# Convolutions of the delta heads read the projection from PSUM, and the heads' program order is replaced

## The edit

The raw copy goes, with its three tensors and its semaphore. VectorE's taps read PSUM, and PE waits for the last tap (semaphore "conv") of what was in a bank before it projects into it again. The four lists of ORDER are new; step names mean the same as before.

```diff
--- before.py
+++ after.py
@@ -1265,19 +1265,19 @@
 
 ORDER = {
     "PE": """
-        L.proj.2.0.0 X.ks.4 O.z128 L.proj.2.0.1 X.w.4 O.w.0 L.proj.2.1.0 X.s.4 O.s.0 S.v_turn.0 S.v_turn.1 L.proj.2.1.1 O.ks.1 L.pair.0 X.ks.5
-        L.pair.1 L.pair.2 O.w.1 X.w.5 S.k_turn.1 O.s.1 X.s.5 Y.o_turn S.y32 O.ks.2 X.ks.6 E.proj.0.0.0 E.proj.0.0.1 S.z32 X.w.6 O.w.2 S.gate.0
-        E.proj.0.1.0 X.pw.6 O.s.2 S.y64 L.k_turn.0 E.proj.0.1.1 S.gate.1 X.s.6 O.ks.3 S.z64 X.ks.7 O.w.3 Y.out X.w.7 E.proj.1.1.0 O.s.3 E.proj.1.1.1
-        S.y128 X.pw.7""",
+        L.pair.1 L.pair.2 O.w.1 E.proj.0.0.0 E.proj.0.0.1 X.ks.6 Y.o_turn O.s.1 S.k_turn.1 E.proj.0.1.0 X.w.6 E.proj.0.1.1 O.ks.2 S.y64 O.w.2 X.pw.6
+        X.s.6 O.s.2 S.z64 S.gate.0 O.ks.3 X.ks.7 S.gate.1 O.w.3 L.v_turn.0 X.w.7 S.y128 O.s.3 E.proj.1.1.0 E.proj.1.1.1 X.pw.7 O.ks.4 S.z128
+        L.k_turn.0 O.w.4 E.proj.2.0.0 O.s.4 L.v_turn.1 S.w.0 O.ks.5 E.proj.2.0.1 S.s.0 E.proj.2.1.0 O.w.5 E.proj.2.1.1 L.y32 S.ks.1 E.pair.0 Y.out
+        O.s.5 L.z32""",
     "ACT": """
-        L.silu.0 X.round_wo S.v_turn.0 L.round S.v_turn.1 L.silu.1 L.tap.2.0 Y.norm O.w.1 X.w.5 S.spread L.blocks S.y32 L.tap.2.1 Y.o_turn X.w.6
-        O.w.2 Y.og E.tap.0.0 X.pw.6 S.y64 S.diag S.gate E.tap.0.1 O.w.3 S.z64 X.w.7 E.tap.1.1 S.y128 X.pw.7 L.silu.2 S.z128 O.w.4 S.w.0""",
+        S.spread S.v_turn.1 L.tap.2.0 L.silu.0 X.w.5 L.tap.2.1 L.silu.1 S.y32 L.round Y.norm L.silu.2 O.w.1 L.blocks Y.o_turn E.tap.0.0 E.tap.0.1
+        X.w.6 S.y64 O.w.2 S.diag S.z64 O.w.3 X.w.7 X.pw.6 S.y128 E.tap.1.1 S.gate Y.og X.pw.7 L.v_turn.0 O.w.4 S.z128 X.round_wo S.w.0""",
     "DVE": """
-        L.conv.1.2 O.s.0 L.decay O.ks.1 L.pair.0 X.ks.5 L.pair.1 S.columns L.pair.2 S.turned O.s.1 X.s.5 L.lanes S.k_turn.1 X.ks.6 O.ks.2 L.conv.2.0
-        S.whole Y.o_turn L.conv.2.1 O.s.2 L.conv.2.2 X.s.6 O.ks.3 X.ks.7 E.conv.0.0 E.conv.0.1 O.s.3 E.conv.0.2 X.pw.6 O.ks.4 L.k_turn.0 X.pw.7
-        X.stats E.conv.1.0 Y.out O.s.4 E.conv.1.1""",
+        L.lanes Y.o_turn O.ks.2 S.k_turn.1 E.conv.0.0 X.s.6 O.s.2 E.conv.0.1 O.ks.3 X.ks.7 E.conv.0.2 O.s.3 X.pw.6 E.conv.1.0 O.ks.4 X.pw.7
+        E.conv.1.1 O.s.4 L.columns X.stats E.conv.1.2 O.ks.5 L.k_turn.0 L.turned S.s.0 E.decay E.conv.2.0 S.ks.1 E.conv.2.1 E.pair.0 E.conv.2.2
+        E.pair.1 O.s.5 E.pair.2 Y.out L.whole O.ks.6 S.s.1""",
     "POOL": """
-        L.qg Y.wo L.solve.0 L.solve.1 Y.og L.solve.2 L.solve.3 E.scalars X.stats L.solve.4 E.split""",
+        L.solve.2 L.solve.3 L.solve.4 E.scalars Y.og X.stats X.wo E.split L.qg E.solve.0 E.solve.1""",
 }
 
 
@@ -1306,8 +1306,6 @@
     acc_kv, acc_q = sb("acc_kv", [P, 2, T]), sb("acc_q", [P, OT + HALO])
     acc = [acc_kv[:, 0], acc_q[:], acc_kv[:, 1]]
 
-    raw_k, raw_q, raw_v = sb("raw_k", [P, T]), sb("raw_q", [P, OT + HALO]), sb("raw_v", [P, T])
-    raw = [raw_k, raw_q, raw_v]
     gb = sb("gb", [P, OC, P])
     abc, dec = sb("abc", [P, TB, W1]), sb("dec", [P, TB, W1])
     half, unit = sb("half", [P, 3]), sb("unit", [P, HB // WAYS, 2, HB])
@@ -1350,7 +1348,7 @@
             ("z2", 1, 0), *both("ks", 7), *both("w", 8), ("pw", OC, 4 * OC), *both("s", 7),
             ("o_turned", 1, 2), ("outp", 1, 2),
 
-            ("raw", 5, 0), ("tap", 5, 0), ("graw", 1, 0), ("silu", 3, 0), ("v_tok", 2, 0), ("ad", 4, 0), ("spread", 2, 0), ("yh", 1, 0), ("ym", 1, 0), ("diag", 6, 0), ("off64", 3, 0), ("y2_out", 2, 0),
+            ("tap", 5, 0), ("graw", 1, 0), ("silu", 3, 0), ("v_tok", 2, 0), ("ad", 4, 0), ("spread", 2, 0), ("yh", 1, 0), ("ym", 1, 0), ("diag", 6, 0), ("off64", 3, 0), ("y2_out", 2, 0),
             ("off128", 2, 0), *both("w_out", 8), ("o", OC, 0), ("normed", 1, 1), ("affine", 1, 0),
 
             ("conv", 9, 0), ("dec", 1, 0), ("ap", len(PAIRS), 0), ("k_tok", 2, 0), ("lane", 1, 0), ("cols", 1, 0), ("tp", 1, 0), ("ttp", 2, 0),
@@ -1559,9 +1557,9 @@
             if k == 0:
                 if i == 0 and h == 0:
                     pe.wait_ge(w_split, n + 1)
-                before = (n, {(1, 1): (0, 1), (2, 0): (0, 0), (2, 1): (1, 1)}[i, h]) if i else (n - 1, (2, h))
-                if before[0] >= 0:
-                    W("tap", before[0], PROJECTED[before[1]])
+                of, before = (n, {(1, 1): 0, (2, 0): 0, (2, 1): 1}[i, h]) if i else (n - 1, 2)
+                if of >= 0:
+                    W("conv", of, 3 * before + 3)
             if i == 1:
                 last = products(ps[:, PROJ + h, 0:OT + HALO], n, i, slice(T - OT - HALO, T), k)
             else:
@@ -1746,11 +1744,8 @@
                 else:
                     W("v_turned", n - 1, 2)
             W("proj", n, PROJECTED[i, h])
-            if (h == 0 or i == 1) and n >= 1:
-                W("conv", n - 1, 3 * i + 3)
             t = slice(0, OT + HALO) if i == 1 else slice(h * HALF, (h + 1) * HALF)
             src = ps[:, PROJ + h, 0:OT + HALO] if i == 1 else ps[:, PROJ + h, :]
-            nc.scalar.activation(raw[i][:, t], src, ACT.Copy).then_inc(SEM["raw"][0], 1)
             inc(nc.scalar.activation(acc[i][:, t], src, ACT.Identity, bias=par[p][:, 12 + i:13 + i], scale=par[p][:, 4 * i + 3:4 * i + 4]), "tap")
 
         def round_(n):
@@ -1905,11 +1900,10 @@
 
             d, j, p = m + 1, 2 - m, n % 2
             if m == 0:
-                W("raw", n, PROJECTED[i, 1])
                 W("tap", n, PROJECTED[i, 1])
             else:
                 W("conv", n, 3 * i + m)
-            src = raw[i][:, 0:raw[i].shape[1] - d]
+            src = ps[:, PROJ + 1, 0:OT + HALO - d] if i == 1 else flat(ps[:, PROJ:PROJ + 2, :])[:, 0:T - d]
             inc(nc.vector.scalar_tensor_tensor(acc[i][:, d:], src, par[p][:, 4 * i + j:4 * i + j + 1], acc[i][:, d:], ALU.mult, ALU.add), "conv")
 
         def decay(n):
```

## The computation

```python
q = _silu(_dwconv_causal(x @ Wq, conv_q_w, conv_q_b))     # 4 taps along the tokens
k = _silu(_dwconv_causal(x @ Wk, conv_k_w, conv_k_b))
v = _silu(_dwconv_causal(x @ Wv, conv_v_w, conv_v_b))
...
def step(S, inp):                                         # over the tokens
    qt, kt, vt, at, bt = inp
    err = jnp.einsum('bhvk,bhk->bhv', S, kt) - vt
    S = at[..., None, None] * S - bt[..., None, None] * err[..., None] * kt[:, :, None, :]
    o = jnp.einsum('bhvk,bhk->bhv', S, qt)
    return (S, o)
...
o = (o - mu) * jax.lax.rsqrt(var + 1e-05) * ln_w + ln_b
g = jax.nn.sigmoid(x @ Wg).reshape(B, T, H, DV)
return (o * g).reshape(B, T, H * DV) @ Wo
```

## The kernel as it stood

| | |
|---|---|
| time, median of 3 runs (lowest to highest) | 880.18 us (877.98 to 890.31) |
| time of the profiled execution | 874.91 us |
| its span on the slowest core (all cores) | 873.2 us (861.4 to 873.2) |
| mean granted clock, median of either die | 0.949 |
| busy share of the span: PE, DVE, ACT, POOL | 88%, 71%, 66%, 59% |

### Profiler output for the unedited kernel

One profiled execution on the slowest core, in us unless ns is written; L12 is line 12 of the kernel. 1 busy time (PEld: TensorE's weight loads), 2 busy tenths in 40 slices (PEclk: granted clock), 3 DMA queues, 4 the chain that ended last, 5 costly groups with the idle time before them and its releaser, 6 DMA issues.

```text
span 873.2 us, 22442 instructions; the slowest of 8 cores (861.4 to 873.2 us)
## 1 busy us (share of the span) xinstructions
PE 764.3 (88%) x8810; PEld 542.5 (62%) x8810; DVE 622.5 (71%) x994; ACT 573.0 (66%) x1265; POOL 514.1 (59%) x978
## 2 busy tenths in 40 slices
PE   6889999999989999665889898899999999988875
PEld 3575333333313789654777777777777777877665
DVE  1758889898831647376678898888898887885235
ACT  1203888888866343364778888888888887877332
POOL 8022444444451134268777888988888887874122
PEclk9988999999978999897789999999999999999698
DMA  7520011110000000041102122112222112103000
GB/s 211 130 85 17 24 36 36 37 36 10 9 8 6 2 1 1 16 129 55 36 22 57 56 64 62 28 37 63 63 62 58 20 49 63 44 9 98 7 2 13
DMA packets 42609, 38.48 MB, mean 44 GB/s; under 512 B 9668, under 2 KB 36804, under 8 KB 42504
## 3 DMA queue, kind: packets, MB, share of 16 engines
q1 hardware_dynamic: 42504, 37.05, 16.1%
HBM read 33.30 MB, written 2.36 MB: 41 GB/s over the span
## 4 chain that ended last, share of the span: by engine, by line
DVE 19%; PE 11%; ACT 10%; issue 8%; POOL 3%; POOLq 0%; DVEq 0%; ACTq 0%
DVE d_acc_kv L1913 6%; DVE d_dec L1922 3%; DVE d_acc_q L1913 3%; ACT d_tt L1844 2%; ACT d_ad L1801 2%; PE ps L1686 2%; ACT d_acc_kv L1754 2%; PE ps L1554 2%; DVE d_r_sb L1977 2%; DVE d_ktok L1943 1%; ACT d_raw_k L1753 1%; POOL d_inv L1509 1%; POOL d_term L1502 1%; PE ps L1673 1%; PE ps L1694 1%
## 5 line engine op out<-in xcount | busy, mean ns | idle before, releaser
L610 ACT ACTIVATE a_prob<-ps 128x512 f32<-128x512 f32 (+2 forms) x320 | 155.7, 558 | 77.7 <-PE ps L575 75.3
L635 DVE TENSOR_REDUCE a_mx<-ps 128x2 f32<-128x1024 f32 (+3 forms) x160 | 169.3, 1113 | 31.6 <-PE ps L557 27.3
L1554 PE MATMUL ps<-x1p,d_w_parts 128*128 128x512 f32 (+2 forms) x576 | 152.3, 390 | 12.6 <-ACT d_acc_kv L1754 9.1
L1509 POOL TENSOR_TENSOR d_inv<-d_inv,d_term 128x24 f32<-128x24 f32 (+5 forms) x224 | 137.0, 611 | 17.6
L1554 PEld LDWEIGHTS ps<-x1p,d_w_parts 128*128 128x128 f32 x576 | 95.0, 197 | 27.9 <-ACT d_acc_kv L1754 14.0
L512 POOL TENSOR_SCALAR_AFFINE_SELECT a_prob<-a_prob 128x128 f32<-128x128 f32 (+1 forms) x192 | 59.7, 326 | 81.1 <-ACT a_prob L610 78.7
L1502 POOL TENSOR_TENSOR d_term<-d_lane,d_inv 128x24 f32<-128x24 f32 (+5 forms) x224 | 82.6, 369 | 15.4
L589 PE MATMUL ps<-a_prob,a_v 128*32 128x512 f32 (+3 forms) x768 | 85.7, 528 | 4.3 <-POOL a_prob L512 4.3
L1913 DVE SCALAR_TENSOR_TENSOR d_acc_kv<-d_raw_k,d_par,d_acc_kv 128x1023 f32<-128x1023 f32 (+2 forms) x48 | 62.9, 1311 | 33.5 <-ACT d_acc_kv L1754 32.9
L575 PE MATMUL ps<-q,k 51*128 51x512 bf16 (+2 forms) x320 | 82.1, 383 | 2.0 <-ACT a_prob L610 1.3
L551 PE MATMUL ps<-k,q 48*128 48x512 bf16 (+3 forms) x384 | 67.5, 335 | 3.8 <-DVE a_mx L635 1.8
(11 more groups left out here) (253 smaller groups left out, 1739.1 us busy)
## 6 DMA issues: line engine op xcount, KB each, us to landing
d_wr<-in_dw SPq DMA_DIRECT2D x16, 512.0 KB, 4.2
d_abc<-scratch_alpha SPq DMA_DIRECT2D x16, 512.0 KB, 4.2
d_gb<-scratch_g SPq DMA_DIRECT2D x16, 128.0 KB, 4.2
d_wo<-in_wo SPq DMA_DIRECT2D x16, 128.0 KB
scratch_q<-p_parts SPq DMA_DIRECT2D x12, 128.0 KB, 2.4
q<-scratch_q SPq DMA_DIRECT2D x16, 96.0 KB
q<-a_nparts SPq DMA_DIRECT2D x96, 2.0 KB
x_tok<-in_x SPq DMA_DIRECT2D x2, 512.0 KB
```

What stands on the lines that cost most here:

```text
L610: inc(nc.scalar.activation(prob[:, y % PB, g:g + heads, off:], ps[:, PLACE["st", n, x], 0:heads * w].rearrange("p (h c) -> p h c", c=w), A ...
L635: inc(nc.vector.tensor_reduce(out, ps[:, bank:bank + 2, 0:heads * w].rearrange("p r (h c) -> p r h c", c=w), AX.X, ALU.max, negate=True), ...
L1509: inc(nc.gpsimd.tensor_tensor(rest, rest, term[:, 0:known, :, i + 1:], ALU.subtract), "solved")
L1554: last = nc.tensor.matmul(out, wp[g][:, k, i, :], xp[:, part, k, tokens], start=(k == 0 and j == 0), stop=(k == KE - 1 and j == 2))
```

## Forecast, written ahead of the run

GpSimd, at about 26 of 26.28 us, was taken as fullest; relieved, PE's 24 us becomes tightest. The period falls 2.2 us, over some 17 periods 37 us, and 880 less 37 is 843 us, range 822 to 867.

## Timing with the edit

New time over old: 0.9665, so faster.

| | before | after |
|---|---|---|
| time, median of 5 runs each (lowest to highest) | 877.98 us (876.86 to 890.31) | 845.70 us (843.45 to 853.69) |
| ratio, 95% interval | | 0.9665 [0.9624, 0.9706]: faster |
| profiled execution, and its span on the slowest core | 874.91 us, 873.2 us | 853.69 us, 852.0 us |
| spans of all cores | 861.4 to 873.2 us | 830.3 to 852.0 us |
| busy time in the span: DVE, ACT, POOL | 622.5, 573.0, 514.1 us | 602.9, 531.6, 419.1 us |

A forecast was written before the change was run, and what follows sets the result against it.

The forecast's parts named there:

- The reason given for the old period: Steady period per head: GpSimd, busy 23.28 us plus some 3 us of hand-over, sits at about 26 of 26.28 us.
- GpSimd's solve steps: Six long taps per head each stretch one GpSimd solve step by about 0.87 us; PSUM source frees 5.2 us per head.
- The long taps: VectorE's long convolution taps should stay near 1.2 us when they read PSUM.
- the short ones: VectorE's short taps for q should fall from 850 ns in the mean to about 450, saving 1.2 us of VectorE.
- PE was to become the tightest engine: PE's 24 us per head becomes tightest, beside GpSimd 21, VectorE 21, ScalarE 19; period falls 2.2 us to about 24.
- Over some 17 periods 37 us: Whole kernel: the 2.2 us fall per period, over some 17 periods, gives 37 us off 880 us.
- ScalarE's 2.7 us: ScalarE loses five raw copies per head, about 2.7 us, leaving it needing 19 us per head.
- The other side: PE waits before projections: 3.5 us uncovered grows the period by about 1.3 us, time about 902 us; slower given 0.06.
- 8.7 us of longer bank holding: The projection's two banks, held until three taps are done: about 3.7 us longer for k and v each, 1.3 for q.

## Afterwards

### Why the prediction was right, and where it wasn't

The kernel took 845.7 us where 843 was predicted. What made it faster is that two changes, each a clear loss alone, remove each other's cost. The new order with copies and SBUF taps took 931.2 us (1.066 of before); PSUM taps in nearly the old order took 1093.5 us (1.250, of which the few moved entries alone made 1.047); both together took 0.9665. Before, the period was held by a chain that ran back and forth between VectorE and ScalarE, over taps and raw copies (14.0 and 7.1 of 26.28 us), with GpSimd nowhere on it; now it is 24.15 us, held by PE (12.0 us of the chain, and 23.70 us busy) and VectorE's taps (VectorE has 11.4 us of the chain). In the new order the step from SBUF to PSUM taps is worth 931.2 to 881.9 us, and the copies that then nothing needs another 881.9 to 845.7 us.

- The reason given for the old period failed: GpSimd, at about 26 of 26.28 us with its hand-over, was taken for the engine that holds it. The chain of the kernel before has no GpSimd instruction in that period nor in the ones beside it. Where VectorE's taps and GpSimd got into each other's way, it was VectorE's side that lay on the path: its three short taps took 850 ns in the mean and take 470 now. A period is set by a ring of dependent steps on several engines, and a stall counts where it lies on the ring. In the new order GpSimd's does: with that order alone GpSimd has 11.4 us of the chain, and the solve of a head takes 13.4 us with SBUF taps and 10.2 us with PSUM taps. With PSUM taps in the old order GpSimd is busy for only 15.80 us and the period is 40.69 us.
- GpSimd's solve steps, stretched from 0.25 to 1.12 us by taps with two SBUF inputs, were to be free, for 5.2 us per head. Right as to its work, and shown: busy time fell from 23.28 to 17.87 us in a period, and a step beside a tap from PSUM takes 0.24 us.
- The long taps were to stay near 1.2 us and the short ones to fall from 850 to 450 ns. Right: 1269 and 470 ns, the short ones because the stretched ones among them are gone (their median was 486 ns before).
- PE was to become the tightest engine, and the period to fall by 2.2 us to about 24. Right: 24.15 us, PE busy for 23.70 of it.
- "Over some 17 periods 37 us" was mis-sized: 16 heads make 15 intervals, so 15 x 2.13 = 32 us. From the first to the last head's first state copy core 5, whose clock in the changed kernel stayed at 1.00 up to the last interval, gained 386.2 - 354.3 = 31.9 us, the slowest core of the two profiles only 392.0 - 371.0 = 21.0 us, as its first periods took 29.5, 27.9 and 27.9 us behind late loads of the convolution weights. The medians of the runs differ by 32.3 us. That the whole came out within 3 us is in part luck: the start of the sum, 880 us, lay 2 us above the median of five runs and took back part of the 5 us that 17 periods were too many. And that the period fell just to PE's 24 us was foreseen from the wrong engine giving way.
- ScalarE's 2.7 us were counted as room on an engine off the path and gave nothing to the sum. This step failed as well: with the five copies per head put back into the changed kernel, read by nothing, it took 881.9 us, 36 us more, though ScalarE was busy for less than 22 us of the 25.81 us period. Each copy stood between a projection and the tap that waits for it, and copies were on the chain of the kernel before too.
- The other side was told as 902 us, if the order left 3.5 us of the 8.7 us of longer bank holding uncovered. The mechanism is real and its price without cover was put too small: with PSUM taps in nearly the old order PE waited 162.3 us for taps, the period was 40.69 us where the same order with SBUF taps had 28.97, and the time was 1093.5 us. That the new order covers it was assumed; in its steady period PE waits for no tap.

Open: what stopped PE for 1.70 and 2.45 us amid its small matmuls on core 0 when the convolution weights were loaded earlier, and whether that earlier load (841.6 us, ratio 0.9602 [0.9538, 0.9666]) is a gain as a whole. How the 49 us between 931.2 and 881.9 us divide between GpSimd's shorter solve and VectorE's own shorter taps was not taken apart.

### What to carry to other kernels

Where engines walk through fixed lists, cost a change of source and a change of order together: what frees a buffer later needs an order that asks for it later, and an order packed tightly needs every stretched or spare instruction off its ring. Before an engine is called the one that holds the period, look whether the chain that ended last runs over it: the fullest but one, at 23.28 us busy of 26.28, wasn't on it at all. A copy on an engine with room isn't free when the next engine waits right behind it. Here VectorE taps that read one operand from PSUM left GpSimd alone at no cost to themselves (1269 ns against 1300), so where GpSimd does small dependent steps, look at what VectorE reads beside each long one.

### What was unexpected in the hardware

- The stall works both ways and reaches short work: a GpSimd step of 0.29 us took 1.38 us beside a tap, a GpSimd instruction on 128 x 2 numbers 2.67 instead of 0.70 us beside a scan, and a VectorE tap of 1.27 us took 2.77 us beside GpSimd's split of the weights, which itself took 3.33 instead of 2.36 us.
- A short stop of PE can cost more than its length. On one core of the run with the earlier load PE stood still for 1.70 and 2.45 us, and at both stops the clock fell from the 2.4 to the 1.2 GHz level, the second time until 9 us after PE was back at work; two periods grew from 24.2 to 26.9 and 30.9 us, while core 1 kept 1.00. Not each stop does it: the same core stood still for 1.54 us before its matmul at 433.19 us and kept its clock.
